# k/v, q and o products from f16 halves, with scales found on the chip

### Which function is being tuned?

```python
q = relu(einsum('ble,fe->blf', xn, Wq) + bq)      # xn = layernorm(x)
k = relu(einsum('ble,fe->blf', xn, Wk) + bk)
v = einsum('ble,fe->blf', xn, Wv) + bv
# 16 heads of 16; q_ = [q*sin, q*cos], k_ = [k*sin, k*cos]
kv = einsum('nld,nlm->ndm', k_, v)
z = 1.0 / maximum(einsum('nld,nd->nl', q_, k_.sum(axis=1)), 1e-4)
attn = einsum('nld,ndm->nlm', q_, kv) * z[:, :, None]
out = einsum('ble,fe->blf', attn, Wo) + bo
x = x + layernorm(out)
# then x + layernorm(ffn(layernorm(x))): 256 -> 1024 -> 1024 -> 256, weights of +1 and -1
```

### Which lines change?

The k/v and q projections of chunks 4 to 15 and the o projections of all chunks take f16 halves in place of f32r; chunks 0 to 3 keep f32r halves for k/v and q, in tiles of their own (`first_x`). The weights are multiplied by a power of two before they are split into halves, and so is the attention result; the inverse power is applied in the operations that read the products from PSUM. The powers are found on the chip: VectorE reduces the absolute values of each weight over a partition, GpSimd writes the 128 x 4 maxima to DRAM and reads them back to every partition, and VectorE works out the scales. ScalarE makes the scaled high halves, VectorE the low ones. Parts of the feed-forward weights are made one or more chunks later than before, and chunks 4 and 6 of x are loaded earlier than before relative to the position rows.

```diff
+SHARE = 64.0
+FIRST_HALF = 4
+EXPONENT = 0x7F800000
+TINY = 2.0 ** -100
+W_TOP = 2.0 ** 14
+ATT_DOWN = 2.0 ** -9
...
-        wo_hi = sb("wo_hi", [P, KE, E], F32R)
-        wo_lo = sb("wo_lo", [P, KE, E], F32R)
+        wkvs_hi = sb("wkvs_hi", [P, KE, 2 * E], F16)
...
+        wo_hi = sb("wo_hi", [P, KE, E], F16)
...
-        xt_hi = sb("xt_hi", [P, KE, CH], F32R)
+        xt_hi = sb("xt_hi", [P, KE, CH], F16)
...
-        att_hi = sb("att_hi", [P, KE, CH], F32R)
+        att_hi = sb("att_hi", [P, KE, CH], F16)
...
         def halves(a):
-            return (att_hi, att_lo) if isinstance(a, int) and a == 1 else (xt_hi, xt_lo)
+            return first_x[a % 2] if full(a) else (xt_hi, xt_lo)
+
+        def full(a):
+            return isinstance(a, int) and a < FIRST_HALF
...
@@ SyncE @@
             load_x(3)
+            load_x(4)
             load_rows(0, 0)
             load_xr(0)
-            for a in range(4, 6):
-                load_x(a)
+            load_x(5)
+            load_x(6)
             load_rows(1, 1)
...
@@ TensorE, project_q and project_kv @@
+                w_hi, w_lo = (wq_hi, wq_lo) if full(a) else (wqs_hi, wqs_lo)
...
-            project(1)
-            with pe.Fori(2, NB - 1) as a:
+            for a in range(1, FIRST_HALF):
+                project(a)
+            pe.wait_ge(s_wsl, 2)
+            with pe.Fori(FIRST_HALF, NB - 1) as a:
                 project(a)
...
@@ ScalarE @@
-                                         bias=bq_col[:, h:h + 1]).then_inc(s_q, 1)
+                                         bias=bq_col[:, h:h + 1], scale=1.0 if full(a) else w_down[:, 2:3]
+                                         ).then_inc(s_q, 1)
...
             split_x(1)
-            act.wait_ge(s_first, 16 * FIRST_LOADS)
-            nc.scalar.activation(wo_hi[:], wo_f, ACT.Copy).then_inc(s_whi, 1)
-            nc.scalar.activation(bkv_hl[:], bkv_row[:], ACT.Copy).then_inc(s_bhi, 1)
...
+            def scaled_hi(*parts):
+                for dst, src, by in parts:
+                    nc.scalar.activation(dst[:], src, ACT.Copy, scale=by).then_inc(s_wsh, 1)
+
             project(1)
-            with act.Fori(2, NB - 1) as a:
+            project(2)
+            act.wait_ge(s_ws, 10)
+            scaled_hi((wkvs_hi, wkv_f, w_up[:, 0:1]), (wqs_hi, wq_f, w_up[:, 2:3]))
+            project(3)
+            scaled_hi((wo_hi, wo_f, w_up[:, 3:4]), (bkv_hl, bkv_row[:], b_up[:]))
+            with act.Fori(FIRST_HALF, NB - 1) as a:
                 project(a)
...
@@ VectorE @@
-                nc.vector.tensor_tensor(kv[:, t, :, 0:PW], banks[t % len(banks)][:].rearrange("p (j c) -> p j c", c=PW),
-                                        bkv_row[:].rearrange("p (j c) -> p j c", c=PW), ALU.add).then_inc(s_kv, 1)
+                if full(a):
+                    nc.vector.tensor_tensor(dst, src, row, ALU.add).then_inc(s_kv, 1)
+                else:
+                    nc.vector.scalar_tensor_tensor(out=dst, in0=src, scalar=w_down[:, 0:1], in1=row,
+                                                   op0=ALU.mult, op1=ALU.add).then_inc(s_kv, 1)
...
+            def weight_maxima():
+                nc.vector.tensor_reduce(w_top[:, 0:2], wkv_f.rearrange("p k (s f) -> p s k f", s=2), XY, ALU.max,
+                                        apply_absolute_value=True).then_inc(s_top, 1)
+                for n, w in ((2, wq_f), (3, wo_f)):
+                    nc.vector.tensor_reduce(w_top[:, n:n + 1], w, XY, ALU.max, apply_absolute_value=True
+                                            ).then_inc(s_top, 1)
+                nc.vector.tensor_reduce(b_top[:], bkv_row[:].rearrange("p (s f) -> p s f", s=2), X, ALU.max,
+                                        apply_absolute_value=True).then_inc(s_top, 1)
+
+            def weight_scales():
+                dve.wait_ge(s_tops, 16)
+                nc.vector.tensor_reduce(w_max[:], tops.rearrange("p (n c) -> p c n", c=4), X, ALU.max).then_inc(s_ws, 1)
...
+            def scaled_lo(n, dst, src, by, hi):
+                dve.wait_ge(s_wsh, n)
+                nc.vector.scalar_tensor_tensor(out=dst, in0=src, scalar=by, in1=hi, op0=ALU.mult, op1=ALU.subtract
+                                               ).then_inc(s_wsl, 1)
...
-            parts = {1: lambda: w0_half_part(0), 2: lambda: w0_half_part(1),
-                     3: lambda: (w0_difference(), q_odd(0)), 4: lambda: (w1_part(0), w1_part(1)),
-                     5: lambda: (w1_part(2), w1_part(3)), 6: lambda: (w2_whole(), q_odd(1))}
+            parts = {1: weight_maxima, 2: lambda: (weight_scales(), w0_half_part(0)),
+                     3: lambda: (scaled_kv_q(), w0_half_part(1)), 4: lambda: (w0_difference(), scaled_rest()),
+                     5: lambda: (q_odd(0), w1_part(0)), 6: lambda: (w1_part(1), w1_part(2))}
...
@@ VectorE, chunk 7 @@
             for t in range(T):
                 bias_kv(a, t, wide)
+                if t == 0:
+                    w1_part(3)
+                    w2_whole()
+                if t == 1:
+                    q_odd(1)
                 relu_k(a, t)
...
@@ GpSimd @@
             scale_terms()
-            pool.wait_ge(s_wlo, 3)
+            pool.wait_ge(s_xn, 2 * T)
+            pool.wait_ge(s_top, 3)
+            pool.dma_start(tops_d, w_top[:]).then_inc(s_topd, 16)
+            pool.wait_ge(s_topd, 16)
+            pool.dma_start(tops, tops_d.rearrange("(o p) c -> o (p c)", o=1).to_broadcast([P, 4 * P])).then_inc(s_tops, 16)
+            pool.wait_ge(s_wsl, 3)
             q_even(0)
```

More of the change, by code:

```diff
@@ L35 @@
 F32 = mybir.dt.float32
+X, XY = mybir.AxisListType.X, mybir.AxisListType.XY
 F32R = mybir.dt.float32r
@@ L63 @@
 OUT_SCALE = 8.0 / H1_SCALE
-SHARE_BITS = int(np.float32(2.0 / P).view(np.uint32))
+SHARE = 64.0
[4 more added lines that the diff above has]
+ATT_DOWN = 2.0 ** -9
 def shape_tables():
@@ L85, in merged_rows, with build @@
     return (k * P + (c - turn) % (P // PW) * PW + r).reshape(-1)
-def build(nc, x, wq_t, wkv_t, wo_t, bq, bkv, bo, k0, k1, k2, scales, rows_d, cols_d, ident_d, mask_d, out):
+def build(nc, x, wq_t, wkv_t, wo_t, bq, bkv, bo, k0, k1, k2, scales, rows_d, cols_d, ident_d, mask_d, tops_d, out):
     ctx = ExitStack()
@@ L104, in build @@
         wkv_lo = sb("wkv_lo", [P, KE, 2 * E], F32R)
-        wo_hi = sb("wo_hi", [P, KE, E], F32R)
-        wo_lo = sb("wo_lo", [P, KE, E], F32R)
+        wkvs_hi = sb("wkvs_hi", [P, KE, 2 * E], F16)
+        wkvs_lo = sb("wkvs_lo", [P, KE, 2 * E], F16)
+        wqs_hi = sb("wqs_hi", [P, KE, E], F16)
+        wqs_lo = sb("wqs_lo", [P, KE, E], F16)
+        wo_hi = sb("wo_hi", [P, KE, E], F16)
+        wo_lo = sb("wo_lo", [P, KE, E], F16)
+        w_top = sb("w_top", [P, 4])
+        b_top = sb("b_top", [P, 2])
+        w_max = sb("w_max", [P, 4])
+        w_exp = sb("w_exp", [P, 4])
+        w_neg = sb("w_neg", [P, 4])
+        w_up = sb("w_up", [P, 4])
+        w_down = sb("w_down", [P, 4])
+        b_up = sb("b_up", [P, 1])
+        o_down = sb("o_down", [P, 1])
+        half_up = sb("half_up", [P, 2])
+        pos_down = sb("pos_down", [P, 2, T, 2])
         bq_col = sb("bq_col", [P, KE])
@@ L120, in build @@
         xn = sb("xn", [P, T, E])
-        xt_hi = sb("xt_hi", [P, KE, CH], F32R)
-        xt_lo = sb("xt_lo", [P, KE, CH], F32R)
+        xt_hi = sb("xt_hi", [P, KE, CH], F16)
+        xt_lo = sb("xt_lo", [P, KE, CH], F16)
         q_all = sb("q_all", [P, KE, L])
@@ L131, in build @@
         zero_w = sb("zero_w", [P, CH], F16)
-        share = sb("share", [P, P], F32R)
-        bkv_hl = sb("bkv_hl", [P, 2 * E], F32R)
+        share = sb("share", [P, P], F16)
+        bkv_hl = sb("bkv_hl", [P, 2 * E], F16)
         hm = sb("hm", [P, 2, KE, PW])
@@ L139, in build @@
         qsc1 = sb("qsc1", [P, 2, KE, CH])
+        with ExitStack() as early:
+            first_x = tuple(tuple(early.enter_context(nc.sbuf_tensor("first_%d_%s" % (n, part), [P, KE, CH], F32R))
+                                  for part in ("hi", "lo")) for n in range(2))
         att = sb("att", [P, KE, CH])
         num_e = sb("num_e", [P, KE, CH])
+        ob = sb("ob", [P, T, E])
+        x2_hi = sb("x2_hi", [P, KE, CH], F16)
+        x2_lo = sb("x2_lo", [P, KE, CH], F16)
         den = sb("den", [P, CH])
         rec = num_e
-        att_hi = sb("att_hi", [P, KE, CH], F32R)
-        att_lo = sb("att_lo", [P, KE, CH], F32R)
+        att_hi = sb("att_hi", [P, KE, CH], F16)
+        att_lo = sb("att_lo", [P, KE, CH], F16)
         x1n = sb("x1n", [P, T, E])
-        ob = sb("ob", [P, T, E])
         low_half, high_half = mask[:, 4:5], mask[:, 5:6]
-        x2_hi = sb("x2_hi", [P, KE, CH], F16)
-        x2_lo = sb("x2_lo", [P, KE, CH], F16)
+        low_up, high_up = half_up[:, 0:1], half_up[:, 1:2]
         h1_hi = sb("h1_hi", [P, KF, CH], F16)
@@ L159, in build @@
         x_1 = fo
+        tops = fo[:].rearrange("p t e -> p (t e)")[:, 0:4 * P]
         wq_f = raw[:, 0, :].rearrange("p (k e) -> p k e", k=KE)
@@ L230, in build @@
```

(98 more changed lines are left out.)

### What does the profiler show before the change?

The page is one execution under the profiler, slowest core; times in us unless marked ns, Lnnn a source line. Parts: engine busy times, 40 slices in busy tenths (PEclk is TensorE's granted clock), DMA queues, the critical chain, the costliest instruction groups (busy, mean ns, idle before and its releaser), DMA issues.

```text
span 947.6 us, 17768 instructions
## 1 busy us (share of the span) xinstructions
PE 931.2 (98%) x6382; PEld 555.4 (59%) x6382; DVE 652.5 (69%) x1524; ACT 440.5 (46%) x876; POOL 100.8 (11%) x126
## 2 busy tenths in 40 slices
PE   9999889999999999999999999999999999999997
PEld 6877655665656556565564646555555555555644
DVE  7687889657776767777578585857575857576243
ACT  5677555545544544444434343443434343434232
POOL 0110021102020110202002020201011111101000
PEclk9999999999999999999999999999999999999999
DMA  6442313240512305132130504141414141111010
GB/s 210 123 100 84 63 45 79 54 92 1 123 22 66 78 0 125 19 79 43 36 88 18 106 20 101 23 98 26 96 29 93 32 90 44 22 44 23 1 23 23
DMA packets 29158, 57.90 MB, mean 61 GB/s; under 512 B 7616, under 2 KB 10432, under 8 KB 29120
## 3 DMA queue, kind: packets, MB, share of 16 engines
q1 hardware_dynamic: 26960, 49.54, 21.3%
q0 software_dynamic: 2160, 7.87, 5.3%
HBM read 24.35 MB, written 16.25 MB: 43 GB/s over the span
## 4 chain that ended last, share of the span: by engine, by line
PE 89%; DVE 6%; ACT 2%; SPq 1%; DMA 1%; issue 1%; ACTq 0%; DVEq 0%
PE ffp L406 38%; PE wp L406 17%; PE acc L406 15%; PE yp L406 13%; PE acc L461 2%; PE wp L510 2%; PE yp L490 1%; PE wp L424 1%; SPq L330 1%; DMA xa<-x 1%; DVE den L1190 1%; ACT xn L783 1%; DVE h_lo L1038 1%; ACT q_all L798 0%; DVE att L1174 0%
## 5 line engine op out<-in xcount | busy, mean ns | idle before, releaser
L406 PE MATMUL ffp<-h_hi,w 128*128 128x512 f16 x704 | 267.3, 380 | 0.0
L406 PE MATMUL ffp<-h_lo,w 128*128 128x512 f16 x704 | 266.8, 379 | 0.0
L1038 DVE SCALAR_TENSOR_TENSOR h_lo<-ffp,h_hi 128x512 f16<-128x512 f32 x152 | 104.0, 688 | 146.8 <-ACT h_hi L840 146.6
L840 ACT ACTIVATE h_hi<-ffp 128x512 f16<-128x512 f32 x152 | 90.1, 592 | 161.8 <-PE ffp L406 161.6
L406 PE MATMUL acc<-h_hi,w 128*128 128x512 f16 x320 | 121.4, 379 | 0.0
L406 PE MATMUL acc<-h_lo,w 128*128 128x512 f16 x320 | 121.3, 379 | 0.0
L406 PEld LDWEIGHTS ffp<-h_hi,w 128*128 128x128 f16 x704 | 68.8, 98 | 89.0 <-issue 11.3
L406 PEld LDWEIGHTS ffp<-h_lo,w 128*128 128x128 f16 x704 | 69.0, 98 | 77.2
L406 PE MATMUL yp<-w,h_hi 128*128 128x256 f16 x496 | 110.4, 273 | 0.0
L406 PE MATMUL yp<-w,h_lo 128*128 128x256 f16 x496 | 110.2, 273 | 0.0
L1543 POOL DMA_DIRECT2D out<-fo x15 | 13.4, 892 | 548.0 <-ACT fo L846 548.0
(11 more groups left out here) (249 smaller groups left out, 1672.5 us busy)
## 6 DMA issues: line engine op xcount, KB each, us to landing
q_dup<-q_all SPq DMA_DIRECT2D x256, 64.0 KB
x1n<-x SPq DMA_DIRECT2D x16, 512.0 KB, 3.4
out<-x1n SPq DMA_DIRECT2D x15, 512.0 KB, 2.8
out<-fo POOLq DMA_DIRECT2D x15, 512.0 KB, 5.4
xa<-x SPq DMA_DIRECT2D x14, 512.0 KB, 3.4
pos_rows<-pos_rows_in SPq DMA_DIRECT2D x16, 256.0 KB, 3.0
h_hi<-k SPq DMA_DIRECT2D x2, 512.0 KB, 8.5
xa<-x SPq DMA_DIRECT2D x2, 256.0 KB, 2.9
```

What stands on the lines that cost most here:

```text
L406: return nc.tensor.matmul(dst, lhs, rhs, start=start, stop=stop)
L840: nc.scalar.activation(dst, hidden_bank(n, second)[:], ACT.Relu).then_inc(s_hh, 1)
L1038: return nc.vector.scalar_tensor_tensor(out=dst, in0=src, scalar=scalar, in1=hi, op0=sign_op, op1=ALU.subtract)
```

### How long did it take before?

| what | us |
|---|---|
| time, median of 3 runs (lowest, highest) | 949.01 (948.48, 949.39) |
| the profiled execution's own time | 949.32 |
| its span in the profile | 947.6 |
| TensorE (PE) busy | 931.2, 98% |
| VectorE (DVE) busy | 652.5, 69% |
| ScalarE (ACT) busy | 440.5, 46% |
| spacing of starts, f16 products of 512 columns: (330.50 - 327.69) / 13 | 0.216 |
| spacing of starts, f32r products of 512 columns: (333.46 - 331.62) / 8 | 0.230 |
| spacing of starts, f16 products of 256 columns: (309.20 - 306.03) / 29 | 0.109 |
| spacing of starts, f32r products of 256 columns: (322.71 - 321.39) / 11 | 0.120 |

### Did it help?

The edit hardly moved the run time (+0.18%).

| | before | changed |
|---|---|---|
| time, median of 20 runs (lowest, highest) | 949.18 (948.35, 949.87) | 951.12 (949.44, 952.73) |
| the profiled execution's own time | 949.32 | 951.57 |
| its span | 947.6 | 949.9 |
| TensorE busy | 931.2 | 921.8 |
| VectorE busy | 652.5 | 662.3 |

The ratio is 1.0018, with a 95% interval of 1.0012 to 1.0024: the changed kernel is slower by 1.9 us, 0.18%, where 940.8 us were forecast.

A forecast was written before the change was run, and what follows sets the result against it. TensorE was taken to bound the kernel: 10.3 us saved by cheaper products, less 0.6 for the turn and 1.5 for added work, gives 8.2 us. Predicted 940.8 us, range 937.5 to 945.5.

The forecast's parts named there:

- the charge of 1 to 2 us: Before about 95 us: net about 6 us of added VectorE work, mostly absorbed by slack, costs 1 to 2 us.
- a slack read from busy time: First projection stage: VectorE busy 17.41 of 20 us, leaving about 1.3 us per chunk of about 10.6 us.
- The price of a product: Projections on TensorE: f16 halves save 14 ns per 512-column product, 11 ns per 256-column one; together 10.3 us.
- the stretch in which TensorE never waits: Six chunks of k/v/q and fifteen of o: about 7 us of the saving, paid out in full.
- 2.0 us for chunks 4 to 7: Part of the 10.3 us saved by cheaper products that lies in chunks 4 to 7.
- the turn: Between 95 and 130 us, TensorE partly waits for VectorE; half of the 1.3 us saved there is counted.
- The trip of the maxima through DRAM: The scale's round trip through DRAM has a whole chunk to land.
- The strongest way to the other side: Added VectorE and ScalarE work stalls chunks 1 to 7 about 1.5 us each, delays head matrices: about 950.5 us; slower 0.03.

### Why was the prediction wrong?

The forecast was 940.8 us (937.5 to 945.5), the measured time 951.12 us against 949.18 before.

**The main cause.** SyncE issues, in this order, the second load of position rows, 16 copies of q and the load of chunk 7's x. The rows may be loaded only when VectorE and GpSimd have both made their half of the product of q and position rows for chunk 0. The change moves VectorE's half (`q_odd(0)`) from the work of chunk 3 to that of chunk 5, where it ends at 68.8 us instead of 50.4. The copies then take 11.6 us to issue, and the load of chunk 7's x stands behind them. It was issued at 80.95 us instead of 70.22, VectorE waited 12.0 us for it, TensorE 11.1 us, and TensorE then ran its first work at the 1.2 GHz level, which cost 1.7 us more. With the load of chunk 7's x put ahead of the copies and nothing else altered, the kernel took 939.19 us instead of 951.12. With VectorE's half moved and SyncE's loads in the changed order, and nothing else altered, the kernel before took 957.61 us, 8.3 us more than without. So the cause is shown from both sides.

VectorE's half is not all of the delay. GpSimd's half waits for the scaled low half of wo and ends at 62.5 us (41.4 before). With VectorE's half early the load of chunk 7's x could have been issued at about 62.5 + 0.4 + 10.4 = 73.3 us and about 4 of the 12 us of VectorE's wait would have stayed (an estimate; no run kept VectorE's half in chunk 3). Nor could it simply have stayed there: in the changed order the copies of q for chunk 0, which both halves read, are issued until 48.1 us instead of 36.9, because the load of chunk 4's x now stands ahead of them.

**The step that failed** is the charge of 1 to 2 us for what the change adds and moves on VectorE and ScalarE before about 95 us ("Added, all on VectorE and ScalarE before about 95 us"). It counted what these operations cost in time on their own engines, against a slack read from busy time. It put at nothing what they release. With the stall in it that stretch lost about 12 us. An operation of 1.28 us, no dearer than before, held back another engine's queue by 6.4 us, and with GpSimd's half by 18.4 us (position rows loaded at 68.92 instead of 50.51). The clue was in the kernel and the diff: `load_rows` in SyncE's program waits for `s_qc`, the count that `q_odd` raises, and the diff moves both `q_odd` and SyncE's loads. The trace of the kernel before even had the price of a late x, in a small case. There the load of chunk 4's x stands behind 16 copies and another load of 512 KB, is issued at 37.58 us and lands 6.0 us later. VectorE waited 2.84 us for it, TensorE 1.15 us:

```profile
43.63 0.75 DVE L1043 BATCH_NORM_STATS2 ln_a_stats<-xa 128x6 f32<-128x256 f32 x2 [2.84 <-DMA xa<-x]
```

The run of issues itself is what is long: 16 copies took 10.4 us and more, while one load of 512 KB landed in 3.4 us in the median. The Trainium skill, in "DMA: Bandwidth & Descriptors", section "Issuing engines are not separate DMA queues", says that the time a sequencer takes to start a DMA is "usually small relative to the DMA itself". For one copy the trace agrees roughly: the last was issued at 80.30 us, its issue took 0.61 us, and GpSimd started on its data at 82.83. Sixteen in a row are not small for the load behind them. SyncE issued practically without a gap from 69.29 to 80.95 us. The Trainium skill, in "Perfetto Trace Analysis", section "What 'DMA-bound' means", lists an issuing engine's track that is solid with DMA slices as a bound of its own, and for this stretch the trace agrees.

**The price of a product** was right for o and too small for k, v and q. For the 256-column o products the spacing of starts fell from 0.120 to 0.109 us ((329.95 - 327.44) / 23 after), as forecast. For the 512-column ones the forecast took 14 ns from a group of k/v products and used it for q as well. Measured over whole steps (from the attention products of one chunk to those of the next), a step without projections fell from 46.68 to 46.43 us, which is the 24 o products at 11 ns (0.26 us), and a step with projections from 57.28 to 56.31 us. That leaves 0.71 us for its 36 k/v and q products, 20 ns each. The q products make the difference: from the last product ahead of the sums of k and v to the first behind the 12 q products it took 4.37 us before (293.66 to 298.03) and 4.05 after (301.48 to 305.53), 27 ns for each.

The forecast for the stretch in which TensorE never waits was about 7 us. From the attention products of chunk 2 to the end it took 947.6 - 148.2 = 799.4 us before and 949.9 - 158.7 = 791.2 us after, 8.2 us less. Six chunks of k, v and q at 0.71 us and fifteen of o at 0.26 us give 8.2.

**The size of the charge for added work**, 1 to 2 us, can be judged apart from the stall only by an estimate. At the start of chunk 6, behind the search, the scaling and two f16 chunks, the changed kernel was 1.7 us ahead. But the products of chunks 4 and 5 were forecast to bring 1.0 us, and in chunk 3, where the products are the same, it gained 1.5 us (12.1 us before, 10.6 after, from transposes to transposes), because chunk 4's x no longer came late. So the added work had cost about 0.8 us by then. With the load of chunk 7's x put ahead of the copies, the kernel reached the attention of chunk 2 1.8 us before the old one (146.4 against 148.2 us). The forecast terms for that part are 2.0 us for chunks 4 to 7 and 0.6 for the turn; with the 1.5 us from chunk 3, about 2.3 us went to added and moved work. The charge was of the right size or somewhat low. That this kernel, 10.1 us faster than the one before, lies in the forecast range is in part a balance: 1.2 us more than forecast in the last stretch, 1.5 us from the order of the loads that was not in the sum, and about 0.8 us more charge. The run without the search (950.55 us, 0.6 us less) does not price it, as the load of chunk 7's x was issued at the same 80.95 us. The trip of the maxima through DRAM had, as forecast, a whole chunk to land.

**The strongest way to the other side** was named as the added VectorE and ScalarE work stalling each chunk by 1.5 us, at 950.5 us. Its figure came within 0.6 us of the measured time by luck, for its mechanism was wrong: the loss sits in one wait inside one chunk, leaving the search out left it in place, and moving one load ahead removed it.

**The turn** between the head matrices and the second attention was to give half of 1.3 us. It gave 0.1 us (10.6 us behind at its start, 10.5 at the attention of chunk 2). TensorE waited 7.4 us in it instead of 6.0, so longer waits took up what cheaper products gave: the direction was as forecast, the size less.

### What carries over to other kernels?

When an operation is moved in one engine's order, follow the semaphore that it raises to every engine that waits for it, and then what stands behind the waiter in its queue; the cost of the move can be there and not in the operation. Read the DMA queue's timeline as an engine of its own: count the issues ahead of the load that the next stage needs, and put loads with a deadline ahead of long runs of small copies. A slack read as a share of busy time says what work an engine can take up; it says nothing about how late one operation in it may end.

### What did the runs show of the hardware?

One issue of a 64 KB copy on SyncE took 0.607 us in the median (0.65 from start to start) and up to 1.87 us, so the runs of 16 ahead of chunk 7's or chunk 8's x held the queue for 10.4 to 11.6 us.

A product with two SBUF inputs on VectorE (1.28 us for two of 128 x 512) and one on GpSimd (2.5 us) running side by side took 3.34 and 3.52 us. From the first start to the last end (59.83 to 63.90 us) it was 4.07 us, about the sum of the two. The Trainium skill, in "SBUF — State Buffer", section "SBUF: two separate sides", says that VectorE and GpSimd share a port pair as an exclusive lock, which a VectorE operation with two SBUF inputs takes against a GpSimd operation that reads SBUF, and that the loser blocks for the whole instruction. By that rule the trace agrees in the total: 1.28 + 2.5 is 3.8 us. Which of the single operations held the port pair when, it does not show.

f32r products of 512 columns are spaced 0.230 us (k/v) and 0.234 us (q, (297.80 - 295.46) / 10), f32r products of 256 columns 0.120 us; f16 products of the same shapes 0.216 and 0.109 us. The weight loads beside them take 188 to 194 ns with f32r and 98 to 102 ns with f16. The loads overlap with products, so that they are the reason is not shown.

TensorE's granted clock fell from the 2.4 to the 1.2 GHz level during an idle stretch of 11.1 us (0.50 from 84 us on) and was still there when work resumed at 91.48 us, until after 96 us. The transposes and sums of one chunk took 3.8 us in it instead of 2.1.
